# A GNN and expert layer: register loads between score products, feature rows over two queues, degree sums a step later

### What does this kernel compute?

```python
def _gcn_conv(x, W, b, src, dst, inv_sqrt_deg, n_nodes):
    h = x @ W
    norm = inv_sqrt_deg[src] * inv_sqrt_deg[dst]
    msg = h[src] * norm[:, None]
    out = jax.ops.segment_sum(msg, dst, num_segments=n_nodes)
    return out + b
...
deg = jax.ops.segment_sum(jnp.ones_like(dst, dtype=x.dtype), dst, num_segments=n)
inv_sqrt_deg = jnp.where(deg > 0, jax.lax.rsqrt(jnp.maximum(deg, 1.0)), 0.0)
h = jax.nn.relu(_gcn_conv(_layernorm(x), W1, b1, src, dst, inv_sqrt_deg, n))
x = x + _gcn_conv(h, W2, b2, src, dst, inv_sqrt_deg, n)
y = _layernorm(x)
base = y @ W.T
ret = where(arange(4) == argmax(lw), lw, 0)   # lw: softmax of a cosine router
x = x + base + sum(ret[e] * (y @ Wd[e].T @ Wu[e].T))
```

### What does the change do?

The load of 8 column registers becomes two loads of 4, and both stand between the score products of the step (after the products of chunk positions 4 and 1) instead of behind the column reads. VectorE cuts the sources before it reduces the destinations, and copies the flag before it makes the keys. The rows of part 1 of the first three feature buffers go over ScalarE's queue, the other two parts stay on SyncE's. The degree products, and with them GpSimd's factors, come one step later.

```diff
--- before.py
+++ after.py
@@ -59,7 +59,8 @@
 T1_SCALE = 8.0
 
 KG = 7
-KROW = 8
+KROW, WIDE = 8, 4
+LOAD_AFTER = {4: 1, 1: 0}
 KRING = 4 * KG
 SRING = 7 * KG
 SLOTS = MT + 1
@@ -142,8 +143,8 @@
 STATS_AT = by_step((3 + 2 * i, NT - 1 - i) for i in range(NT))
 POOL_LO = 4
 BATCHES = ((6, 10), (3, 6), (1, 3))
-DEG_AT = by_step((ended(SPT * g) + 5, g) for g in range(NT - 1, 0, -1))
-FACTOR_AT = {ended(SPT * b[0]) + 5: b for b in BATCHES}
+DEG_AT = by_step((ended(SPT * g) + 6, g) for g in range(NT - 1, 0, -1))
+FACTOR_AT = {ended(SPT * b[0]) + 6: b for b in BATCHES}
 VAL_AT = by_step((ended(SPT * b0) + 6 + b1 - 1 - g, g) for b0, b1 in BATCHES for g in range(b1 - 1, b0 - 1, -1))
 HI_AT = by_step((ended(SPT * b0) + 8 + b1 - 1 - g, g) for b0, b1 in BATCHES for g in range(b1 - 1, b0 - 1, -1))
 LO_AT = by_step((ended(SPT * b0) + 9 + 2 * (b1 - 1 - g), g) for b0, b1 in BATCHES
@@ -441,9 +442,9 @@
                 m = rows(t, N)
                 sp.dma_start(x_raw[0:m, t, :], x[t * P:t * P + m, :]).then_inc(x_in[t], 16)
 
-            def load_features(q):
+            def load_features(q, ks):
                 r = (NF - 1 - q) * FSLOT
-                for k in (2, 0, 1):
+                for k in ks:
                     sp.dma_start(feat_rows[k:k + 1, q % FBUFS, :], feat[r % P:r % P + FSLOT, r // P, k, :])\
                         .then_inc(feat_in[q % FBUFS], 16)
 
@@ -462,9 +463,8 @@
             load_x(NT - 2)
             sp.wait_ge(S_["feat_ones"], 1)
             sp.wait_ge(S_["feat_made_a"], 2)
-            sp.wait_ge(S_["feat_made_v"], 1)
             for q in range(FBUFS):
-                load_features(q)
+                load_features(q, (2, 0))
             for t in range(NT - 3, -1, -1):
                 load_x(t)
             for i in range(2):
@@ -474,7 +474,7 @@
             with sp.If(bad == 0):
                 for q in range(FBUFS, NF):
                     sp.wait_ge(S_["score_made"], step_of(FSLOT * (NF - 1 - (q - FBUFS))) + 1)
-                    load_features(q)
+                    load_features(q, (2, 0, 1))
             with sp.Else():
                 sp.wait_ge(S_["flag_set"], 1)
             second_x = [i for i, l in enumerate(loads) if l[:2] == ("split", "Wpd")][2]
@@ -641,21 +641,21 @@
             link(V.tensor_scalar(number, number, NCH + 0.5, None, ALU.is_lt))
             V.tensor_tensor(low_end, low_end, number, ALU.mult).then_inc(S_["reach_made"], 1)
 
+            dve.wait_ge(S_["src_in"], 16)
+            V.tensor_scalar(low_i, src_i, P - 1, None, ALU.bitwise_and).then_inc(S_["sources_cut"], 1)
             dve.wait_ge(S_["dst_in"], 16)
             link(V.scalar_tensor_tensor(max_i, dst_i, float(NWIN * W), dst_i, ALU.is_lt, ALU.mult))
             V.tensor_reduce(cmax, max_i, AX_X, ALU.max)
             link(V.tensor_reduce(cmin, dst_i, AX_X, ALU.min))
             V.tensor_copy(ends16[:], ends).then_inc(S_["ends_made"], 1)
-            dve.wait_ge(S_["src_in"], 16)
-            V.tensor_scalar(low_i, src_i, P - 1, None, ALU.bitwise_and).then_inc(S_["sources_cut"], 1)
             dve.wait_ge(S_["sources_cut"], 1)
             V.tensor_tensor(sq_i, low_i, low_i, ALU.mult).then_inc(S_["sources_cut"], 1)
             V.tensor_scalar(over13, cmax, float(SPAN - 1), None, ALU.subtract)
             V.tensor_copy(ends_i[:, 0:CG], cmax)
-            V.tensor_scalar(up_i, src_i, P.bit_length() - 1, None, ALU.logical_shift_right)
             dve.wait_ge(S_["sources_cut"], 2)
             dve.wait_ge(S_["feat_made_a"], 1)
             V.tensor_tensor(feat[:, :, 1, :], sq_i, feat[:, :, 0, :], ALU.subtract).then_inc(S_["feat_made_v"], 1)
+            V.tensor_scalar(up_i, src_i, P.bit_length() - 1, None, ALU.logical_shift_right)
 
 
             dve.wait_ge(S_["shifted"], 1)
@@ -668,6 +668,8 @@
                                         ALU.is_gt))
             V.tensor_reduce(badc[:, 0:1], odd, AX_X, ALU.max).then_inc(S_["odd_made"], 1)
             link(V.tensor_tensor(diff_i, dst_i, over13.unsqueeze(2).to_broadcast([P, CG, P]), ALU.subtract))
+            dve.wait_ge(S_["flag_sum"], 1)
+            V.tensor_copy(flag_i[0:1, 0:1], bank[7][0:1, 0:1]).then_inc(S_["flag_set"], 1)
             V.scalar_tensor_tensor(keys[:, 0], diff_i, float(NT), up_i, ALU.mult, ALU.add).then_inc(S_["keys_ready"], 1)
 
             V.tensor_scalar(ends_i[:, CG:2 * CG], ends_i[:, 0:CG], SUP - 1, None, ALU.bitwise_and)
@@ -678,8 +680,6 @@
             dve.wait_ge(S_["consts"], NCONST - 1)
             V.scalar_tensor_tensor(place16[:, 0:CG], ends_i[:, CG:2 * CG], NT / 2, ends_i[:, 3 * CG:4 * CG], ALU.mult,
                                    ALU.add).then_inc(S_["places_cut"], 1)
-            dve.wait_ge(S_["flag_sum"], 1)
-            V.tensor_copy(flag_i[0:1, 0:1], bank[7][0:1, 0:1]).then_inc(S_["flag_set"], 1)
             dve.wait_ge(S_["flag_set"], 1)
 
             def x_val(g):
@@ -1173,6 +1173,11 @@
             act.wait_ge(S_["sources_cut"], 1)
             A(feat[:, :, 0, :], low_i, ACT.Square).then_inc(S_["feat_made_a"], 1)
             A(feat[:, :, 2, :], low_i, ACT.Copy).then_inc(S_["feat_made_a"], 1)
+            act.wait_ge(S_["feat_ones"], 1)
+            act.wait_ge(S_["feat_made_v"], 1)
+            for q in range(FBUFS):
+                r = (NF - 1 - q) * FSLOT
+                act.dma_start(feat_rows[1:2, q, :], feat[r % P:r % P + FSLOT, r // P, 1, :]).then_inc(feat_in[q], 16)
 
             act.wait_ge(S_["places_turned"], 1)
             A(place_row[0:1, :, 0:KG], bank[5][0:1, 0:NG * KG].rearrange("p (g i) -> p g i", i=KG), ACT.Copy, scale=2.0)\
@@ -1474,7 +1479,11 @@
             with pe.If(bad == 0):
                 place = [[pe.alloc_register(f"place{h}_{i}") for i in range(KROW)] for h in range(2)]
 
-                def scores(st):
+                def load_places(st, part):
+                    pe.load(place[st % 2][part * WIDE:(part + 1) * WIDE],
+                            place_row[0:1, NG - 1 - st, part * WIDE:(part + 1) * WIDE])
+
+                def scores(st, then_load=None):
 
                     g = NG - 1 - st
                     if st >= 2:
@@ -1491,6 +1500,8 @@
                             pe.wait_ge(feat_in[q % FBUFS], 48 * (q // FBUFS + 1))
                         ins = T.matmul(score[st % 2][:, k:k + P], feat_rows[:, q % FBUFS, f:f + P], line16[:],
                                        start=True, stop=True)
+                        if then_load is not None and c % KG in LOAD_AFTER:
+                            load_places(then_load, LOAD_AFTER[c % KG])
                     ins.then_inc(S_["score_made"], 1)
 
                 def open_window(u):
@@ -1512,16 +1523,18 @@
                 for st in range(AHEAD):
                     scores(st)
                 pe.wait_ge(S_["places_made"], 1)
-                pe.load(place[0], place_row[0:1, NG - 1, :])
+                for part in range(KROW // WIDE):
+                    load_places(0, part)
                 for st in range(NG):
                     g = NG - 1 - st
                     n = min(KG, NCH - KG * g)
                     if st + AHEAD < NG:
-                        scores(st + AHEAD)
+                        scores(st + AHEAD, st + 1)
+                    elif g:
+                        for part in range(KROW // WIDE):
+                            load_places(st + 1, part)
                     at = [pe.snap(r, min_val=512 * WBANK, max_val=512 * (WBANK + WBANKS - 1) + NT * (SUP - 1))
                           for r in place[st % 2][0:n]]
-                    if g:
-                        pe.load(place[(st + 1) % 2], place_row[0:1, g - 1, :])
                     pe.wait_ge(S_["src_made"], st + 1)
                     pe.wait_ge(S_["key_made"], st + 1)
                     for i in range(n - 1, -1, -1):
```

### What does the profiler show before the change?

How to read it: one execution, slowest core, us unless ns; L and a number is a source line. 1 busy time by engine, 2 the same in 40 slices (tenths; PEclk the granted TensorE clock), 3 DMA queues, 4 the chain that set the end, 5 groups by cost and what they waited for, 6 DMA issues and landing times.

```text
span 777.8 us, 11006 instructions
## 1 busy us (share of the span) xinstructions
PE 719.9 (93%) x4182; PEld 399.0 (51%) x4182; DVE 320.8 (41%) x720; ACT 306.2 (39%) x606; POOL 108.0 (14%) x136
## 2 busy tenths in 40 slices
PE   3487789999799999999999999999899999999997
PEld 2466565555345555556444444454455577444443
DVE  7487552334551111334120001007777658942222
ACT  5466562664457565566331134111233244100000
POOL 1259850000000000000000000006600010300000
PEclk9797868999899999999999999999999999999999
DMA  4400002253441322042100122007111031011111
GB/s 141 192 4 4 4 3 86 83 164 102 119 144 60 104 69 87 3 147 97 32 18 27 54 82 82 15 0 265 48 42 43 2 126 47 1 55 54 55 55 48
DMA packets 20269, 53.75 MB, mean 69 GB/s; under 512 B 4151, under 2 KB 6967, under 8 KB 20208
## 3 DMA queue, kind: packets, MB, share of 16 engines
q1 hardware_dynamic: 18256, 46.40, 18.4%
q0 software_dynamic: 1952, 6.49, 2.2%
HBM read 47.52 MB, written 5.12 MB: 68 GB/s over the span
## 4 chain that ended last, share of the span: by engine, by line
PE 69%; DVE 11%; ACT 7%; DMA 6%; issue 4%; POOL 2%; SPq 0%; POOLq 0%; ACTq 0%; DVEq 0%
PE psum L1679 20%; PE psum L1656 18%; PE psum L1769 11%; PE psum L1707 8%; DMA stage<-in_W 4%; PE psum L1532 4%; PE psum L1453 2%; PE psum L1492 2%; DVE arena L840 2%; ACT junk L1256 2%; ACT arena L1138 2%; DVE arena L992 2%; DMA arena<-arena 1%; ACT arena L1253 1%; PE psum L1699 1%
## 5 line engine op out<-in xcount | busy, mean ns | idle before, releaser
L1679 PE MATMUL psum<-arena 128*128 128x512 f16 (+1 forms) x720 | 155.9, 379 | 0.0
L1656 PE MATMUL psum<-arena 128*128 128x417 f16 (+3 forms) x864 | 154.6, 340 | 1.3 <-DVE arena L861 1.3
L1656 PEld LDWEIGHTS psum<-arena 128*128 128x128 f16 (+1 forms) x864 | 85.9, 100 | 69.3 <-DVE arena L861 2.2
L1679 PEld LDWEIGHTS psum<-arena 128*128 128x128 f16 (+1 forms) x720 | 72.3, 101 | 82.6
L1769 PE MATMUL psum<-arena 128*128 128x512 f16 (+1 forms) x480 | 106.5, 382 | 0.7 <-DVE arena L1009 0.7
L1453 PE MATMUL psum<-adj,arena 128*128 128x417 f16 (+3 forms) x480 | 91.6, 352 | 4.5 <-DVE val L855 4.5
L1707 PE MATMUL psum<-arena,adj 128*128 128x512 f16 (+3 forms) x400 | 88.4, 381 | 0.0
L1769 PEld LDWEIGHTS psum<-arena 128*128 128x128 f16 (+1 forms) x480 | 48.5, 101 | 57.1 <-issue 2.2
L1453 PEld LDWEIGHTS psum<-adj,arena 128*128 128x128 f16 (+1 forms) x480 | 47.7, 100 | 45.7 <-issue 5.6
L918 DVE TENSOR_TENSOR arena<-val,arena 128x512 f16<-128x512 f32 (+1 forms) x20 | 13.9, 693 | 127.6 <-ACT arena L1334 127.6
L580 POOL TENSOR_TENSOR arena<-arena,row_bc 128x1024 f32<-128x1024 f32 (+1 forms) x10 | 23.1, 2338 | 301.5 <-DMA arena<-in_x 301.5
(11 more groups left out here) (247 smaller groups left out, 677.1 us busy)
## 6 DMA issues: line engine op xcount, KB each, us to landing
stage<-in_W SPq DMA_DIRECT2D x32, 384.0 KB, 3.1
stage<-in_W SPq DMA_DIRECT2D x22, 512.0 KB, 3.3
arena<-in_x SPq DMA_DIRECT2D x18, 512.0 KB, 7.2
stage<-in_WT SPq DMA_DIRECT2D x12, 512.0 KB, 3.6
out<-arena POOLq DMA_DIRECT2D x9, 512.0 KB, 2.9
stage<-in_WpdT SPq DMA_DIRECT2D x16, 135.5 KB, 2.3
adj<-in_WT SPq DMA_DIRECT2D x4, 512.0 KB, 3.9
arena<-arena SPq DMA_DIRECT2D x60, 4.0 KB, 1.8
```

The costliest lines, as they stand in the source:

```text
L1656: ins = T.matmul(bank[3 * (mt % 2) + j][0:m, 0:n], w1_slot[mt][:, wp, k, 0:m], t1T[tp][:, k, n0:n0 + n], start=(k == 0 and q == 0), stop=( ...
L1679: ins = T.matmul(bank[2 * (t % 3) + j][0:m, :], hT[hp][0:K, k, t * P:t * P + m], w2_slot[k][0:K, wp, j * 512:(j + 1) * 512], start=(k == 0 ...
```

### How fast was the old version?

| | |
|---|---|
| time, median of 3 runs | 777.85 us (777.49 to 779.42) |
| the profiled execution | 779.62 us, its span 777.8 us |
| TensorE busy | 719.9 us, 93% |
| VectorE, ScalarE, GpSimd busy | 320.8, 306.2, 108.0 us |
| slices 1 to 7 of 40 (0 to 136 us), TensorE busy in tenths | 3, 4, 8, 7, 7, 8, 9 |
| the same slices, DMA in GB/s | 141, 192, 4, 4, 4, 3, 86 |

### What did the forecast say?

TensorE's order of work was taken to set the pace in the 45-step loop of the first 119 us. Features, degree sums and loads summed as 777.85 - 3.4 - 2 - 1 = 771.4 us, range 764 to 777.

### Did it help?

About level: a run takes 0.39% more time than it did.

The kernel became slower: 781.90 us (median of 5, 779.97 to 782.75) against 778.12 us for the kernel before in the same rounds (777.49 to 779.42). The ratio is 1.0039, with a 95% interval of 1.0024 to 1.0055, so 2 to 4 us were lost.

A forecast was written before the change was run, and what follows sets the result against it.

The forecast's parts named there:

- I count 1 us: Loop, TensorE's idle 0.52 us between score products and 128x130 products, 9.8 us in 24 places: moved loads gain 1 us.
- The sentence ahead of it: Same TensorE gap: if the sequencer is working through column reads and load, moving the load stretches scores by the gap's loss.
- The way to the other side: Loop: sequencer stops per load, two cost 0.2 us more a step, 9 us, giving 781.5 us; slower by over 0.3%: 0.07.
- the gain of the rest: Loop: the 5.4 us still subtracted in the slower case, beside 9 us lost to two register loads.
- Only where products run at the low clock does it hide: Loop, TensorE's score products: stretching by the moved load hides only at the low clock, so 1 us was counted.
- The feature wait: Products of line 1492 wait 7.97 us for feature rows until 30.83 us; claimed to end some 3.4 us sooner.
- The degree sums a step later: Degree products of line 1444 wait 4.3 us for GpSimd's joins; one step later was counted as 2 us gained.

### Why was the prediction wrong?

The prediction was 771.4 us with a range of 764 to 777, and it gave slower by over 0.3% a chance of 0.07. The kernel took 781.9 us, 3.8 us more than the 778.1 us of the kernel before.

- **The main cause: one register load of 8 columns became two of 4, and TensorE's sequencer stops for each.** With two loads of 4 in place of one of 8, at the old place and with nothing else changed, the kernel took 785.3 us against 778.5, 6.8 us or 0.155 us a step (3.7 to 8.3 us by the interval). With the two loads of 4 among the score products, as changed, and nothing else it took 785.8, 7.3 us more. With everything but the load change it took 775.2 us, 3.3 us less than before. The trace shows the loads: 592 ns for one of 8 columns, 329 ns for each of 4, started 0.4 us apart, and the first register operation of the 128x130 products only after the last of them.
- **"I count 1 us" for the moved loads** is the step that failed, in sign and size: a gain of 1 us was counted, and the loads as changed lost 7.3 us. The sentence ahead of it, that moving the load stretches the scores by what the gap loses, was right for moving alone: with one load of 8 among the score products the first score product stood 1.08 to 1.15 us ahead of the first 128x130 product, near the 1.06 us of before. Moving alone gained nothing either: that kernel took 781.2 us against 778.5. But the change also doubled the number of loads, and that went into no term of the sum. In the kernel after, seven score products went from 0.55 to 1.08 us, the gap behind them only from 0.52 to 0.18.
- **The way to the other side was priced nearly right** ("two loads cost 0.2 us more a step than one of eight, 9 us over 45 steps", 781.5 us): with two loads of 4 it was 0.155 us and 6.8 us at the old place, 0.166 us and 7.3 us among the scores. That 781.5 comes so near the measured 781.9 is partly luck, since the loss was put about 2 us too high and the gain of the rest (5.4 us, measured 3.3) about 2 us too high as well. It got too small a chance. The profile of before had the means to decide. TensorE's gap in front of the 128x130 products was put down to nothing but issue, 24 times, so whatever the sequencer gains in work in a step comes straight out as time. And the load's own line was there to be asked for: 592 ns, more than the whole gap, so that a step is bound by this load and its neighbours. That a load's time isn't in proportion to its length stood there too: in the trace of the kernel before, a load of a single register took 503 ns on one line and 311 ns on another. The Trainium skill, page "DMA: Bandwidth & Descriptors", section "Latency and other measured facts", puts a floor of about 600 ns under a tensor_load; the load of 8 agrees, with 592 ns, and the loads of 4, with 329, lie well below it, so here the measurement decides.
- **"Only where products run at the low clock does it hide"**, the reason given for counting 1 us: in the kernel before the hiding was there already. Between 90 and 96 us the granted clock was 1.00 and a step had scores of 0.55 and a gap of 0.52 us. Between 110 and 116 us it was 0.50 (the 1.2 GHz level), with scores of 0.90 and a gap of 0.16 to 0.20. Both sums are 1.06 to 1.10 us: the load (in the trace it starts about 0.2 us after the first score product) runs beside the products, slower ones cover more of it, and the step takes as long at either level.
- **The feature wait was forecast right**: 3.4 us sooner was said, and it ended 3.1 us sooner (27.69 against 30.83 us), because the x loads started 3.3 us sooner, 1.7 of them by the earlier start of the feature issues and 1.6 by issuing six instead of nine. The kernel with the earlier sources and flag copy and the two queues alone was 2.7 us faster (ratio 0.9965, 0.9948 to 0.9981), so the gain held to the end.
- **The degree sums a step later** were counted at 2 us. Adding them to the earlier features moved the ratio from 0.9965 to 0.9951, about 1.1 us, which the intervals do not part from nothing. Their waits for GpSimd fell from 4.3 to 2.5 us there. In the kernel after they fell to 1.2; part of that is probably the slower loop, which gives GpSimd more time.

The parts add up, all taken from the ratios: -2.7 (features), -1.1 (degree sums) and +6.7 (the load change alone, 1.0086) are +2.9 us, and the ratio of 1.0039 is 3.0 us of 778.

### What carries over to other kernels?

Count the loads of an engine's registers as instructions that stop its sequencer, ask the trace for their own line before moving or cutting them, and don't cut a load that fits in one: in a loop whose gaps are put down to issue, each 0.15 us a step is paid in full. Moving such a load between products only moves the gap (here it even cost 2.7 us). A transfer that waits behind large ones in the same queue comes sooner by what is taken out of the queue ahead of the large ones.

### What did the runs show of the hardware that was not expected?

- The duration of a register load from SBUF doesn't follow its length: 535 ns for 2 registers, 329 ns for 4, 592 ns for 8. In the kernel before two loads of a single register, from neighbouring columns of one tile, took 503 and 311 ns. Why two cost more than four is open; addresses and lengths were not varied one by one.

```profile
L1473 PEldq TENSOR_LOAD <-flag_i x1: 503/503/503, 10.7 to 10.7; - x1
...
L1622 PEldq TENSOR_LOAD <-flag_i x1: 311/311/311, 133.8 to 133.8; - x1
```

- With the load of 8 cut into four loads of 2 at the old place (843.2 us against 778.3), TensorE's products stayed at the slow pace through the whole loop, although the windows show a granted clock of 1.00. Window of that kernel (us, then busy us and count of PE, PEld, DVE, ACT and POOL, PEclk, DMA share, GB/s):

```profile
100.00:124.00 24.00, 12.93 (x129) 10.89 (x128) 6.02 (x11) 7.36 (x13) 14.60 (x19) 1.00 0.01 3
```

and its score products in the step at 100.8 us (shortest, median and longest in ns, first and last start):

```profile
L1497 PE MATMUL psum<-line,arena x7: 314/314/315, 100.8 to 101.4; 128*128 128x128 f16 x7
```

  Seven score products took 0.90 to 0.95 us and one of them 314 ns; in the kernel before they took 0.55 us and 218 ns at a granted clock of 1.00. Once in every step, behind the seven score products, TensorE stood still for about 1.8 us. The Trainium skill, page "TensorE: Matmul & The Clock Gate", section "Wait — 56ns, not 53.3ns?", gives a start-to-start time of 106.7 ns for 128 columns while the array is cold and 55.6 ns once warm. The trace agrees with both: (0.95 - 0.31) / 6 = 0.107 us in the kernel with four loads, and (0.55 - 0.22) / 6 = 0.055 us in the kernel before.

  The 1.00 of that window is not a reading. The trace of the kernel with four loads records no change of the clock before 187.8 us, when the loop was over and products stood close together again, and a stretch without a record is shown as 1.00. From 184.21 us on, ahead of this record, eight products of 417 columns took 2.94 us; from 190.65 us on, behind it, twelve took 2.31 us. The kernel before shows the same at its start: its first record is at 17.8 us, the window from 14 to 17 us shows 1.00, and the seven score products at 14.38 us took 0.91 us. So ahead of the first recorded change the pitch of the products says which level they run at, and the 1.00 doesn't.

```profile
14.00:17.00 3.00, 2.67 (x21) 1.94 (x21) 1.93 (x6) 1.83 (x2) 0.00 (x0) 1.00 0.44 119
...
14.38 0.91 PE L1492 MATMUL psum<-line,arena 128*128 128x128 f16 x7 [0.28 <-issue]
```

  (The kernel before: a window, and a row of TensorE's timeline.)
- A keys comparison of VectorE that takes 0.63 us as a rule took up to 5.4 us in the kernel after, between 65 and 76 us; the longest in the kernel before took 2.1 us. That GpSimd is busy there doesn't explain the difference: between 58 and 78 us it was busy for 17.99 of 20 us in the kernel after and for 19.84 in the kernel before. TensorE waited 1.4 us in all for these comparisons, so they decided nothing here, and the cause was not tried.
